# The third feed-forward layer's k order, and new merge tables, in a hybrid SSM / DeltaNet kernel

## The edit

The third layer took all 8 k tiles of the first half of the tokens, then all 8 of the second half. Now it takes k tiles 0 to 5 of both halves, and then k tiles 6 and 7 of both. The first matmul of the bank alone carries `start`, the last alone `stop`. The point where attention steps may be put between the pieces stands after the first 12 matmuls now, where it stood after 16. All tables of all four engines hold new numbers with the same number of attention steps; of these TensorE's are shown.

```diff
 FIRST_PLAN = {
-    "pe": ("0 0 0 0 0 0 0 0 0 0 0 0 0 0 0 0 0 0 0 0 0 0 0 0 0 1 0 1 1 1 2 0 2 0 0 1 1 2 0 1 0 0 0 0 0 0 3 0 "
-             "3 0 2 0 0 1 2 2 0 2 0 0 0 1 1 3 4 5 0 7 1 2 6 3 21"),
+    "pe": ("0 0 0 0 0 0 0 0 0 0 0 0 0 0 0 0 0 0 0 0 0 0 0 0 0 0 1 0 4 0 2 0 0 0 0 2 0 3 0 2 0 0 0 1 1 2 2 0 "
+             "1 0 0 0 0 2 0 2 0 0 2 2 0 0 3 4 8 1 5 0 1 2 6 16 7"),
...
 PEEL_PLAN = {
-    "pe": ("2 0 0 2 0 1 0 0 0 0 1 1 2 5 0 0 8 0 0 0 0 0 0 0 0 0 0 0 0 0 0 0 0 0 0 0 0 1 0 0 0 0 0 0 3 0 0 0 "
-             "0 0 1 4 1 0 1 4 3 0 2 0 2 0 0 0 1 0 3 0 0 0 1 0 0 0 0 2 0 0 1 0 0 0 0 0 0 0 0 0 0 0 2 0 0"),
+    "pe": ("2 0 0 1 0 0 0 1 0 1 0 3 0 2 0 1 10 0 0 0 1 0 0 0 0 0 0 0 0 0 0 0 1 0 0 0 0 0 0 0 0 0 0 0 0 1 1 "
+             "1 2 2 1 1 2 0 1 2 3 0 0 3 1 0 1 0 0 0 2 0 0 0 0 0 0 1 0 2 0 0 0 0 0 0 0 0 2 0 0 0 1 0 1 0 0"),
...
 BODY_PLAN = {
-    "pe": ("2 0 3 0 0 1 1 0 0 0 1 1 0 0 2 1 32 1 0 0 1 0 0 0 0 1 0 1 0 0 2 1 1 0 0 3 2 1 0 0 2 0 2 0 0 2 1 "
-             "0 0 0 1 2 1 2 1 2 3 1 0 8 2 0 0 0 2 0 4 0 1 0 0 1 0 2 0 3 0 0 0 0 0 0 1 0 3 0 1 0 0 1 1 0 0"),
+    "pe": ("2 0 1 2 0 0 0 2 0 0 2 0 0 2 0 1 32 1 1 1 1 0 1 0 0 1 1 0 0 0 1 0 1 0 0 3 1 1 0 0 1 2 1 0 0 3 1 "
+             "1 0 0 1 1 1 0 2 2 3 1 0 8 2 0 1 0 2 1 3 0 1 0 0 0 0 1 0 4 0 0 0 0 0 0 1 0 3 0 0 0 0 1 2 0 0"),
...
 LATE_PLAN = {
-    "pe": ("1 1 2 1 1 1 0 2 0 3 0 1 0 1 1 2 27 0 0 0 1 1 0 1 1 0 0 1 0 0 0 0 1 0 2 0 1 1 1 0 1 0 2 0 1 2 3 "
-             "1 0 0 2 1 0 0 2 5 6"),
+    "pe": ("2 0 2 1 1 1 2 0 0 2 0 0 1 2 2 1 30 0 0 1 1 1 0 0 0 0 1 1 0 0 0 0 1 0 0 1 1 1 0 0 1 1 0 0 0 3 2 "
+             "1 1 1 1 1 1 1 1 1 9"),
...
 LAST_PLAN = {
-    "pe": ("3 1 3 0 1 2 0 0 0 2 0 0 0 2 1 0 26 1 0 0 1 0 0 0 0 0 0 3 0 0 0 0 1 0 0 0 0 0 0 0 1 0 0 0 0 2 0 "
-             "0 0 0 0 0 2 0 1 0 1"),
+    "pe": ("3 1 2 1 1 2 0 1 0 2 0 0 0 0 2 1 29 1 0 0 0 0 1 0 0 0 0 0 0 0 0 0 0 0 0 1 0 0 0 0 0 0 0 0 0 2 0 "
+             "0 1 0 0 0 1 0 1 0 1"),
...
@@ -1347,16 +1347,19 @@
                         xt(p, s0 + XT_SLICE, p + 1, 0)
                     yield s0 + W3_SLICE
                     ps = bank(p, s0 + W3_SLICE)
-                    for t in range(2):
-                        if t:
-                            yield s0 + W3_SLICE + 0.5
-                        for k in range(KT):
-                            if t == 0:
-
-                                pe.wait_ge(f_lo.handle, f_lo.at(p, n0 + 2 * KP + k // 2 + 1))
-                            for part in (hA_hi, hA_lo):
-                                last = pe.matmul(ps[:, t * D:(t + 1) * D], part[:, k, t * P:(t + 1) * P], w3_sb[:, k, :],
-                                                 start=(k == 0 and part is hA_hi), stop=(k == KT - 1 and part is hA_lo))
+                    for ks in (range(KT - 2), range(KT - 2, KT)):
+                        for t in range(2):
+                            if ks.start == 0 and t:
+                                yield s0 + W3_SLICE + 0.5
+                            for k in ks:
+                                if t == 0:
+
+                                    pe.wait_ge(f_lo.handle, f_lo.at(p, n0 + 2 * KP + k // 2 + 1))
+                                for part in (hA_hi, hA_lo):
+                                    last = pe.matmul(ps[:, t * D:(t + 1) * D], part[:, k, t * P:(t + 1) * P],
+                                                     w3_sb[:, k, :], start=(k == 0 and t == 0 and part is hA_hi),
+                                                     stop=(k == KT - 1 and t == 1 and part is hA_lo),
+                                                     skip_group_check=True)
 
                     last.then_inc(f_ps.handle, 1 if u + 1 < UNITS or more else 2)
```

## The program it belongs to

```python
x = x + ssm(layernorm(x))        # x is (8, 512, 256), float32
x = x + ffn(layernorm(x))
x = x + deltanet(layernorm(x))
x = x + ffn(layernorm(x))        # the same weights again

def ffn(x):                      # ternary weights times a scale per output
    h = silu(tlin(x, w1_w, w1_s)) * tlin(x, w2_w, w2_s)    # 256 -> 1024
    h = gelu(tlin(h, h1_w, h1_s))                          # 1024 -> 1024, exact gelu
    h = gelu(tlin(h, h2_w, h2_s))                          # 1024 -> 1024
    return tlin(h, w3_w, w3_s)                             # 1024 -> 256
```

## Baseline

| what | value |
|---|---|
| median of 3 runs | 2490.34 us (2489.7 to 2496.93) |
| the profiled execution | 2494.62 us |
| its span | 2492.6 us |
| TensorE (PE) busy | 2245.7 us, 90% |
| VectorE (DVE) busy | 1221.2 us, 49% |
| ScalarE (ACT) busy | 1102.8 us, 44% |
| GpSimd (POOL) busy | 804.7 us, 32% |

### Profiler output for the unedited kernel

The page is one execution under the profiler, slowest core; times in us unless marked ns, Lnnn a source line. Parts: engine busy times, 40 slices in busy tenths (PEclk is TensorE's granted clock), DMA queues, the critical chain, the costliest instruction groups (busy, mean ns, idle before and its releaser), DMA issues.

```text
span 2492.6 us, 60186 instructions
## 1 busy us (share of the span) xinstructions
PE 2245.7 (90%) x24704; PEld 1963.5 (79%) x24704; DVE 1221.2 (49%) x3186; ACT 1102.8 (44%) x2169; POOL 804.7 (32%) x873
## 2 busy tenths in 40 slices
PE   5798985897999989999999989999899999899888
PEld 3577974676888878887788878888798888888788
DVE  4546344455635654355534656346543655434431
ACT  3465431363435733365333654356342664333233
POOL 3222331322333233332333333332332333233233
PEclk8799997898999999999999999999999999999999
DMA  8000001000010001000010000100010000000000
GB/s 258 1 1 1 1 6 29 4 1 3 17 36 2 1 11 39 7 1 2 19 34 4 1 2 18 36 2 1 7 40 10 1 1 18 25 4 19 18 11 9
DMA packets 85456, 43.69 MB, mean 18 GB/s; under 512 B 69936, under 2 KB 80048, under 8 KB 85168
## 3 DMA queue, kind: packets, MB, share of 16 engines
q1 hardware_dynamic: 81504, 28.11, 4.6%
q0 software_dynamic: 3664, 11.53, 1.4%
HBM read 27.05 MB, written 12.58 MB: 16 GB/s over the span
## 4 chain that ended last, share of the span: by engine, by line
PE 55%; issue 16%; DVE 14%; POOL 9%; ACT 3%; DMA 1%; SPq 0%; DVEq 0%; POOLq 0%; ACTq 0%
PE F L1336 23%; PE Q L1395 5%; PE F L1315 5%; POOL hA_lo L604 4%; PE Q L1465 2%; PE F L1358 2%; PE Q L1429 2%; DVE hid L976 2%; POOL hB_lo L604 2%; PE Q L1448 2%; POOL rn L660 2%; DVE Q L1176 2%; DVE ti L1178 2%; PE Q L1433 1%; PE Q L1407 1%
## 5 line engine op out<-in xcount | busy, mean ns | idle before, releaser
L604 POOL TENSOR_TENSOR hA_lo<-hid,hA_hi 128x512 fp32r<-128x512 f32 x256 | 333.4, 1303 | 660.4 <-ACT hA_hi L741 348.0
L1336 PE MATMUL F<-hB_hi,h_sb 128*128 128x256 f32 x2048 | 499.7, 286 | 6.4 <-POOL hB_lo L604 6.4
L1336 PE MATMUL F<-hA_hi,h_sb 128*128 128x256 f32 x2048 | 500.8, 287 | 4.2 <-POOL hA_lo L604 4.2
L1336 PE MATMUL F<-hA_lo,h_sb 128*128 128x256 f32 x2048 | 487.5, 280 | 4.8 <-issue 4.8
L1336 PE MATMUL F<-hB_lo,h_sb 128*128 128x256 f32 x2048 | 488.4, 280 | 0.0
L1336 PEld LDWEIGHTS F<-hB_hi,h_sb 128*128 128x128 f32 x2048 | 387.2, 189 | 16.1 <-POOL hB_lo L604 8.8
L1336 PEld LDWEIGHTS F<-hA_hi,h_sb 128*128 128x128 f32 x2048 | 386.5, 189 | 13.2 <-POOL hA_lo L604 6.4
L1336 PEld LDWEIGHTS F<-hA_lo,h_sb 128*128 128x128 f32 x2048 | 387.1, 189 | 6.9 <-issue 6.6
L1336 PEld LDWEIGHTS F<-hB_lo,h_sb 128*128 128x128 f32 x2048 | 387.9, 189 | 0.0
L1315 PE MATMUL F<-xf_hi,w_sb 128*128 128x256 f32 x1024 | 275.3, 305 | 39.3 <-DVEq L980 21.0
L737 ACT ACTIVATE hid<-F,sh_sb 128x256 f32<-128x256 f32 x256 | 121.7, 475 | 392.2 <-PE F L1336 382.7
(11 more groups left out here) (199 smaller groups left out, 3953.8 us busy)
## 6 DMA issues: line engine op xcount, KB each, us to landing
h_sb<-h_dram POOLq DMA_DIRECT2D x2, 4096.0 KB, 23.8
x_sb<-x_dram SPq DMA_DIRECT2D x8, 512.0 KB, 5.5
a_scr<-amv SPq DMA_DIRECT2D x32, 128.0 KB, 2.3
au<-a_scr SPq DMA_DIRECT2D x8, 512.0 KB, 3.2
t_scr<-ti SPq DMA_DIRECT2D x8, 512.0 KB, 2.6
tbd<-t_scr SPq DMA_DIRECT2D x128, 32.0 KB, 1.9
out_dram<-x_sb SPq DMA_DIRECT2D x8, 512.0 KB, 3.0
w_sb<-w_dram POOLq DMA_DIRECT2D x3, 1024.0 KB, 7.8
```

The lines of the kernel that those rows point to most:

```text
L604: pool.tensor_tensor(lo, hid[:, n % 2], hi.bitcast(F32), ALU.subtract).then_inc(f_lo.handle, 1)
L1336: last = pe.matmul(ps[:, i * TOK:(i + 1) * TOK], w[:, k, o:o + P], part[:, k, :], start=(i == 0 and k == 0 and part is src[0]), stop=(i == ...
```

## Timing with the edit

The kernel now needs 1.6% less time.

The changed kernel takes 2454.39 us (four runs, 2449.8 to 2458.66); the kernel before, in the four runs of the same comparison, 2493.64 us. The ratio is 0.9838, with a 95% interval from 0.9806 to 0.9871: 39 us, or 1.6%, are gone. The profiled executions had spans of 2492.6 and 2456.8 us, 35.8 us apart. In the changed kernel the lines from 1358 on stand one to three lines further down (L1358 is L1359, L1446 is L1449, L1524 is L1527).

What follows compares the result with a forecast made beforehand. TensorE was taken to bound the kernel where the change acts, so its idle time counts. From 2490.3 us, 5.5 for the k order and 2 for the tables were subtracted, giving 2483 us, range 2464 to 2501.

Steps and rivals of the forecast that it cites:

- The k order, 5 to 7 us: Third layer: 12 matmuls put before k tiles 6 and 7 cover nearly all 4.8 us of low-part waits; 5 to 7 us.
- its wait for its PSUM bank: Third layer: 6.6 us waiting for its bank or earlier k tiles, ahead of its first matmul; the k order leaves them.
- The tables, a net 2 us: Whole span: tables only move waits, with no work added or removed; net gain 2 us, spread about 15 either way.
- an early stretch: Early in the span: TensorE busy for 212.98 of 260 us at 0.91 of its clock, listed as something to win.
- the transfer: One TensorE wait of 16.3 us for a transfer; another order was said to shorten it only in part.
- The loop: Loop passes: TensorE busy for 286.29 of 305 us at 0.99 of its clock, so little is left to win.
- The clock: TensorE's clock, quoted as 0.91 in the early stretch and 0.99 in a loop pass; no term of its own.
- The way to slower: Five loop passes: one late VectorE chain in each, 5.6 us per wait, costs 28 us, ending at 2513; slower had chance 0.19.

## Looking back

### Why the prediction was wrong

**The main cause.** The forecast was 2483 us, 7 us less than before; the kernel took 39 us less, 2454.39. The tables made the gain, all of it that can be measured: with the new tables and the old k order the kernel took 2452.66 us against 2493.22 (0.9836, interval 0.9799 to 0.9873), and the full change has 0.9838. They did it by taking idle time from TensorE, 246.9 us before and 212.3 after, with the same busy time (2245.7 and 2244.5). Most of it shows where the pipeline fills and drains. The new tables of FIRST, the first window, alone gave 0.9961, those of FIRST and of PEEL, the window between it and the loop, together 0.9906, and the traces place some 8 us more behind the loop. The loop itself got no shorter by more than its spread.

In PEEL the mechanism is shown: the decay matmuls, which wait for a product of VectorE (`seg`), now have feed-forward matmuls ahead of them while VectorE works. Taking these away again at two places, in TensorE's table of the changed kernel alone, brought waits of 5.65 and 5.92 us (some 0.4 us of each is a matmul without a record), made PEEL 13.8 us longer, and cost 17 us in all by the medians (2471.37 against 2454.39). What shortened FIRST, some 10 us, and the end was not taken apart by a run.

**The k order, 5 to 7 us: right as a mechanism, its sum with the tables open.** The forecast had the new order cover the third layer's wait for the last low part, and leave its wait for its PSUM bank. Both came out with the old tables: weight loads included, the first went from 11.8 us to 0.3, and the second stayed (10.9 and 11.4). Alone the k order gave 5 to 15 us (0.9938 to 0.998). The forecast added it to the tables' part; on top of the new tables it gave nothing that could be measured, 2454.39 us with it and 2452.66 without, and the intervals, 8 to 9 us to either side, leave room for a few microseconds.

**The tables, a net 2 us: this step failed.** They measured 41 us. The forecast listed the right waits (35 us ahead of the decay matmuls, 16 us for a transfer, an early stretch with TensorE busy for 213 of 260 us) and then set them aside, since they "end with chains on VectorE or a transfer, which another order shortens only in part". The chain indeed was not shortened: at the first place in PEEL it took some 5 us from the prefix sums to `seg` before and after. But a wait on such a chain need not be shortened to go; other ready matmuls have to stand ahead of it, and a table can do just that. The waits ahead of the decay matmuls fell from 35.2 to 22.1 us, in PEEL from 11.2 to 2.1 and in FIRST from 24.0 to 20.0. That is a little over a third of the gain; the rest is spread over shorter waits, among them FIRST's ahead of the prefix sums, from 9.6 to 5.6 us. For the transfer the argument held: 16.3 us became 19.1.

**The end of the kernel was left out.** The forecast named the early stretch and the loop. Behind the loop TensorE was idle for 41.8 of 433.0 us in the kernel before, and 7 us of it went with the new tables. These waits were not taken apart by a run.

**The loop: right in its length.** It was said to have little left to win; its five passes went from 1460.1 to 1457.5 us. Its idle time fell more, from 88.1 to 79.7 us, but the same matmuls were busy 5.8 us longer, and why they were is open.

**The clock: not in the sum.** The forecast quoted 0.91 for the early stretch and priced nothing by it. In FIRST, from 150 to 165 us, the granted clock was 0.82 before and 1.00 after; it was 0.77 in the two other profiles with the old FIRST table, and 1.00 in all five with the new one. FIRST's matmuls were busy for 273.9 to 277.6 us in the three profiles with the old table and 267.0 to 271.6 in the five with the new one, so some of FIRST's gain looks like clock. This was read from traces alone; no run changed the clock by itself.

**The range and the way to slower.** With a spread of 15 us for the tables, the range of 2464 to 2501 us missed the time by 10 at its lower end. The way to slower that was feared, one late VectorE chain in each of the five loop passes for 28 us, did not appear. That a table can also lose was right: with four feed-forward pieces moved in TensorE's old PEEL table, to stand ahead of two decay matmuls, the kernel before became 0.29% slower (1.0013 to 1.0046).

### What to carry to other kernels

When several engines run two interleaved streams in a fixed order, measure idle time by stage: a dense loop says nothing of the fill and the drain, where one list of waits added up to tens of microseconds here. A wait that ends with another engine's chain can be won by order alone, if the other stream has enough ready work to cover the length of the chain (here 5 us at one place, or some 43 matmuls at 0.117 us); look in the timeline for long waits with no foreign work ahead of them. The filler has to be ready, and that depends on the tables of the other engines: four pieces moved in TensorE's old table alone ran ahead of ScalarE's and GpSimd's work, waited 2.9 and 1.6 us for it, and the kernel became slower. Whether some other move in one table would have won was not tried.

### What the runs showed of the hardware

Waits of TensorE can cost a second time, by the clock. Feed-forward matmuls start 0.117 us apart at the full 2.4 GHz, and 0.21 us apart where the clock is at 1.2 GHz (in the changed kernel from 501 to 505 us). In the run with four pieces moved in TensorE's old PEEL table, PEEL's idle time was only 2.7 us above the kernel before, but the same matmuls were busy 8.0 us longer, with the granted clock at 0.66 from 560 to 585 us. In this stretch it was 1.00 up to a wait of 1.67 us that ended at 565.65, fell behind it (0.71 from 566 to 568 us, then 0.50), stayed low through waits of 2.91 and 1.59 us for the moved pieces, and was back at 1.00 from 584 us on, behind third-layer matmuls that followed each other without a wait. The kernel before has the same wait of 1.67 us and a fall behind it (0.77 from 568 to 570 us), and was back at 1.00 from 580 us on. The Trainium skill, page "TensorE: Matmul & The Clock Gate", section "Part 1: The HAM clock gate", has the throttled state as the default, which activity releases. The trace agrees here: the clock fell behind a wait and rose behind matmuls without one. This is one execution, the slowest of its twelve, so the 8.0 us is no measure of what the moved pieces cost.

The spread between executions is wide: 19 runs of the kernel before lay between 2485.39 and 2502.24 us, with mean granted clocks of 0.963 to 0.969, a spread of 17 us that is more than the k order alone is worth.
